# A spectral filter stage whose mixing products go to two 64-row halves, with the three recent lags summed in time

### What does this kernel compute?

```python
def _compute_spectral(u, sigma, phi, Mpp, Mpm):
    U_plus, U_minus = _stu_conv(phi, u, PADDED_SL)      # (b, sl, K=16, d)
    s = sigma ** SIGMA_POW
    out = jnp.einsum('btkd,k,kde->bte', U_plus, s, Mpp)
    return out + jnp.einsum('btkd,k,kde->bte', U_minus, s, Mpm)

def _compute_ar_u(Mu, u):                               # k_u = 3 lags
    out = jnp.zeros(u.shape[:2] + (Mu.shape[-1],))
    for i in range(3):
        ui = jnp.pad(u, ((0, 0), (i, 0), (0, 0)))[:, :sl]
        out = out + jnp.einsum('btd,de->bte', ui, Mu[i])
    return out
```

### What does the change do?

Mixing works on the two halves of the rows, each into a bank of its own, and VectorE adds the two at the copy (`join`). The recent lags leave the taps, so that both classes have 16; they are computed in time from the core's own tokens in the mixer's tail (`turn_own`, `turned_high`, `mix_recent`, `keep_recent`) and added at the copy back to time. One copy on ScalarE and one on VectorE take a whole filter tile, where there were two each; there are 2 slots of two banks where there were 3.

```diff
@@ mixer stage: VectorE
+                if t == 23:
+                    v.wait_ge(ut_high, 1)
+                    for n in range(2):
+                        at_ = slice(2 + 512 * n, 514 + 512 * n)
+                        v.tensor_tensor(ut[1][:, at_], own_turned[n], ut[0][:, at_].bitcast(F32), ALU.subtract)
+                    v.scalar_tensor_tensor(out=ut[1][:, 0:2], in0=ps_x[:, 126:128], scalar=mats.earlier, in1=ut[0][:, 0:2].bitcast(F32),
+                                           op0=ALU.mult, op1=ALU.subtract).then_inc(ut_ready, 1)
@@ mixer stage: ScalarE
+            def turned_high():
+                s_.wait_ge(ut_turned, 1)
+                for n in range(2):
+                    s_.activation(ut[0][:, 2 + 512 * n:514 + 512 * n], own_turned[n], ACT.Copy)
+                s_.activation(ut[0][:, 0:2], ps_x[:, 126:128], ACT.Copy, scale=mats.earlier).then_inc(ut_high, 1)
+            def keep_recent():
+                for n in range(2):
+                    s_.wait_ge(recent_done, n + 1)
+                    s_.activation(stu.recent[:, chunk(n)], own_turned[n], ACT.Copy)
...
+                if t == 23:
+                    turned_high()
                 for j in at(t, 23):
                     block_highs(j)
+                if t == 25:
+                    keep_recent()
@@ mixer stage: TensorE
+            def turn_own():
+                pe.wait_ge(f_ready, CONVS)
+                pe.wait_ge(u_normed_by_act, 2)
+                for i in range(OWN):
+                    pe.transpose(own_turned[i // STEP][:, HW * (i % STEP):HW * (i % STEP) + HW], un[0][:, i, :], k.ident[:, :])
+                pe.transpose(ps_x[:, 0:HW], un[1][:, OWN - 1, :], k.ident[:, :]).then_inc(ut_turned, 1)
+            def mix_recent():
+                pe.wait_ge(ut_ready, 1)
+                for n in range(2):
+                    for i in range(3):
+                        last = passes(pe.matmul, own_turned[n], [t_[:, i, :] for t_ in stu.lags],
+                                      [t_[:, 2 - i + 512 * n:514 - i + 512 * n] for t_ in ut], i == 0, i == 2)
+                    last.then_inc(recent_done, 1)
             for t in range(SLOTS):
                 conv(t)
+                if t == 22:
+                    turn_own()
+                if t == 23:
+                    mix_recent()
@@ filter stage
-KC = [FT + 2, FT + 1]
+CW = 2 * DL * FT
-    RING, SLOTS = 8, 3
+    RING, SLOTS = 8, 2
-    TW = (HB + 1) * 2 * max(KC)
+    WIDTH = DL * FT
+    TW = WIDTH + 2 * FT
+    SHARES = 0, 3, 7, 11, FT
@@ filter stage: ScalarE (VectorE's low part is changed in the same way)
-                    for s in range(2):
-                        act.wait_ge(filt_done, 2 * (n * QP + q) + s + 1)
-                        act.activation(spread(w[0], n, q, s), bank(n, q, s), ACT.Copy).then_inc(w_high, 1)
+                    act.wait_ge(filt_done, n * QP + q + 1)
+                    act.activation(spread(w[0], n, q), product(n * QP + q), ACT.Copy).then_inc(w_high, 1)
@@ filter stage: VectorE
+            def join(v, g):
+                for s in range(2):
+                    v.wait_ge(acc_copied, 2 * g + s + 1)
+                    v.tensor_tensor(outputs(g, s), sums(g, 1, s), outputs(g, s), ALU.add).then_inc(acc_joined, 1)
@@ filter stage: TensorE
+                if m >= SLOTS:
+                    pe.wait_ge(w_ready, m - SLOTS + 1)
...
             def mix(n, kk):
-                mm = passes(pe.matmul, acc[:, g % 2, 0:COLS], [x[:, kk, :] for x in mats],
-                            [x[:, n % 2, kk, :] for x in w], c == 0 and kk == 0, c == NC - 1 and kk == KC[c] - 1)
+                for step, (mh, wh) in enumerate(((0, 0), (1, 0), (0, 1))):
+                    for half in range(2):
+                        rows = slice(64 * half, 64 * half + 64)
+                        mm = pe.matmul(acc[:, g % 2, half, 0:COLS], mats[mh][rows, kk, :], w[wh][rows, n % 2, kk, :],
+                                       start=c == 0 and kk == 0 and step == 0, stop=c == NC - 1 and kk == FT - 1 and step == 2)
...
-                        kc = KC[(n - 1) % NC]
-                        for kk in range(kc * q // QP, kc * (q + 1) // QP):
+                        for kk in range(SHARES[q], SHARES[q + 1]):
                             mix(n - 1, kk)
```

More of the change, by code:

```diff
@@ L1491, in stage_mixer @@
         x_stored = [k.sem(f"s7_x{n}_stored") for n in range(2)]
+        ut = [sb(f"s7_ut_{part}", [128, 2 + OWN * HW], F32R) for part in ("high", "low")]
+        own_turned = [ps_b[:, :, :].rearrange("p i w -> p (i w)"), ps_o[:, :, :].rearrange("p i w -> p (i w)")]
+        ut_turned, ut_high, ut_ready = k.sem("s7_ut_turned"), k.sem("s7_ut_high"), k.sem("s7_ut_ready")
+        recent_done = k.sem("s7_recent_done")
         block = ctx.enter_context(nc.Block())
@@ L1865, in _ @@
                                [t_[:, chunk(n)] for t_ in ub[j % 2]]).then_inc(dft_done, 1)
-NK = FT + 2
 NC = 2
-KC = [FT + 2, FT + 1]
 DL = 2 * HB
-COFF = [2 * DL * sum(KC[:c]) for c in range(NC)]
-GW = 2 * DL * sum(KC)
+CW = 2 * DL * FT
+GW = NC * CW
 QP = 4
@@ L1889, in __init__ @@
         self.mats = StuMatrices(k, ctx, self)
-        self.me = pair("me", NK)
-        self.mo = pair("mo", NK - 1)
+        self.me = pair("me", FT)
+        self.mo = pair("mo", FT)
+        self.lags = pair("lags", 3)
+        self.recent = self.x_first[:, QP:2 * QP, :, :].rearrange("p q s d -> p (q s d)")
 class StuMatrices:
@@ L1904, in __init__ @@
         self.z4, self.t4, self.u4 = sb("s7_z4", [128, 4]), sb("s7_t4", [128, 4]), sb("s7_u4", [128, 4])
-        self.one, self.masks = sb("s7_one", [128, 2]), sb("s7_masks", [128, 4, OWN])
+        self.one, self.masks = sb("s7_one", [128, 2]), sb("s7_masks", [128, 5, OWN])
+        self.earlier = self.masks[:, 4, 0:1]
         self.sig, self.sq, self.sr, self.st = (sb(f"s7_{n}", [128, FT]) for n in ("sig", "sq", "sr", "st4"))
@@ L1935, in load_gates @@
         sp.dma_start(self.lw[:, 1, :], sub(a["gumbel"], 0, [[0, 128], [1, 4]])).then_inc(self.gates_loaded, 16)
-        sp.dma_start(self.masks[:, :, :], sub(a["masks"], 0, [[0, 128], [OWN, 4], [1, OWN]])).then_inc(self.gates_loaded, 16)
+        sp.dma_start(self.masks[:, :, :], sub(a["masks"], 0, [[0, 128], [OWN, 5], [1, OWN]])).then_inc(self.gates_loaded, 16)
     def gates(self, p):
@@ L2092, in parts @@
         stu, mut = self.stu, self.mut
-        tails = [(both(stu.me, slice(FT, FT + 2)), mut[:, 0:3:2, :]), (both(stu.mo, slice(FT, FT + 1)), mut[:, 1:2, :])]
         return [(both(stu.me, ks), self.blocked(self.load[:, 0, :])),
-                (both(stu.mo, ks), self.blocked(self.mm[:, :]))] + (tails if h else [])
+                (both(stu.mo, ks), self.blocked(self.mm[:, :]))] + ([(both(stu.lags, slice(0, 3)), mut[:, :, :])] if h else [])
     def taps(self, v):
@@ L2158, in transform @@
                 pe.wait_ge(self.copied, n - 1)
-            at, width = COFF[c] // 2, DL * KC[c]
+            at, width = CW // 2 * c, CW // 2
             pe.matmul(self.ps[:, n % 2, 0:width], self.fdft[:, co, :], self.phi[:, seg, at:at + width],
@@ L2165, in keep @@
             seg, co, c = self.STEPS[n]
-            width = DL * KC[c]
             s.wait_ge(self.done, n + 1)
-            dst = self.g[:, seg, COFF[c]:COFF[c] + 2 * width].rearrange("p (d o k) -> p d o k", o=2, k=KC[c])[:, :, co, :]
-            s.activation(dst, self.ps[:, n % 2, 0:width].rearrange("p (d k) -> p d k", k=KC[c]), ACT.Copy).then_inc(self.copied, 1)
+            dst = self.g[:, seg, CW * c:CW * c + CW].rearrange("p (d o k) -> p d o k", o=2, k=FT)[:, :, co, :]
+            s.activation(dst, self.ps[:, n % 2, 0:CW // 2].rearrange("p (d k) -> p d k", k=FT), ACT.Copy).then_inc(self.copied, 1)
     def store(self, sp, pair):
@@ L2193, in __init__ @@
         pair = lambda name, shape: [k.sb(f"{name}_{part}", shape, F32R, ctx=ctx) for part in ("high", "low")]
-        self.x, self.w = pair("s9_x", [128, XRING, QP, 2, HW]), pair("s9_w", [128, 2, max(KC), 64 * QP])
+        self.x, self.w = pair("s9_x", [128, XRING, QP, 2, HW]), pair("s9_w", [128, 2, FT, 64 * QP])
         matrices = lambda t: t.rearrange("p (n c) -> p n c", c=128)
-        x_half = [t[:, 0:2, :, :, :].rearrange("p g q s d -> p (g q s d)") for t in self.x]
-        w_half = [[t[:, h, :, :].rearrange("p k f -> p (k f)") for t in self.w] for h in range(2)]
+        x_halves = [[t[:, h:h + 2, :, :, :].rearrange("p g q s d -> p (g q s d)") for t in self.x] for h in (0, 2)]
+        w = [t[:, :, :, :].rearrange("p h k f -> p (h k f)") for t in self.w]
         self.sizes = 2 * 7, 2 * 6, 2 * TAPS
[L2200 to L2204, removed]
+        homes = x_halves[0], x_halves[1], w
+        self.bands = [[matrices(t[:, 0:128 * size]) for t in home] for home, size in zip(homes, self.sizes)]
+        mid = 2 * 4 * 4 * PADW
+        self.mid = [t[:, 2 * FT * 64 * QP - mid:].rearrange("p (u m i w) -> p u m i w", u=2, m=4, w=PADW) for t in w]
         flat = lambda t: t[:, :, :].rearrange("p k e -> p (k e)")
```

(87 more changed lines are left out.)

6 lines of the change are left out of this document (2 added, 4 removed).

### What does the profiler show before the change?

How to read it: one execution, slowest core, us unless ns; L and a number is a source line. 1 busy time by engine, 2 the same in 40 slices (tenths; PEclk the granted TensorE clock), 3 DMA queues, 4 the chain that set the end, 5 groups by cost and what they waited for, 6 DMA issues and landing times. The chain is left out here.

```text
span 705.5 us, 9746 instructions; the slowest of 8 cores (700.1 to 705.5 us)
## 1 busy us (share of the span) xinstructions
PE 511.7 (73%) x3363; PEld 377.1 (53%) x3363; DVE 466.8 (66%) x1138; ACT 324.3 (46%) x641; POOL 188.2 (27%) x311
## 2 busy tenths in 40 slices
PE   0774464997295677761273699999999974999694
PEld 0543311222255555541152588888888873777572
DVE  6979796997474687788741777777677727240268
ACT  0364104442284586931743656666566632230043
POOL 1395185885352522324500000000000000000016
PEclk9998585999597899985555699999999996999968
DMA  7697469246870000000576532222243071000001
GB/s 206 174 276 228 100 133 204 59 105 152 165 200 11 1 0 2 1 0 0 137 178 190 154 95 86 86 65 89 92 97 97 1 131 49 1 0 1 0 1 30
DMA packets 70498, 63.48 MB, mean 90 GB/s; under 512 B 12161, under 2 KB 65345, under 8 KB 68786
## 3 DMA queue, kind: packets, MB, share of 16 engines
q1 hardware_dynamic: 68642, 59.12, 32.5%
q10 hardware_dynamic: 1232, 1.64, 1.2%
q0 software_dynamic: 576, 2.10, 1.0%
HBM read 47.00 MB, written 14.40 MB: 87 GB/s over the span
## 5 line engine op out<-in xcount | busy, mean ns | idle before, releaser
L2435 DVE TENSOR_TENSOR s_w_low<-s_psw,s_w_high 128x544 fp32r<-128x544 f32 (+1 forms) x128 | 89.1, 736 | 35.7 <-ACT s_w_high L2399 35.4
L2399 ACT ACTIVATE s_w_high<-s_psw 128x544 fp32r<-128x544 f32 (+1 forms) x128 | 75.0, 635 | 44.7 <-PE s_psw L2464 43.8
L2552 POOL MEMSET stu_me_low<- 128x24 f32 x4 | 0.3, 124 | 230.2 <-POOLq L2268 230.2
L2464 PE MATMUL s_psw<-s_t_high,s_x_high 64*128 64x288 f32 (+1 forms) x256 | 46.2, 354 | 15.5 <-DVE s_t_low L2419 13.5
L148 PE MATMUL s_acc<-s_w_high,stu_me_high 128*128 128x256 f32 x144 | 43.6, 303 | 0.2 <-DVE s_w_low L2435 0.2
L148 PE MATMUL s_acc<-s_w_high,stu_mo_high 128*128 128x256 f32 x136 | 41.0, 301 | 0.0
L149 PE MATMUL s_acc<-s_w_high,stu_me_low 128*128 128x256 f32 x144 | 40.1, 279 | 0.0
L150 PE MATMUL s_acc<-s_w_low,stu_me_high 128*128 128x256 f32 x144 | 40.1, 278 | 0.0
L2464 PEld LDWEIGHTS s_psw<-s_t_high,s_x_high 64*128 64x128 f32 x256 | 25.4, 191 | 25.9 <-DVE s_t_low L2419 14.5
L2464 PE MATMUL s_psw<-s_t_high,s_x_low 64*128 64x288 f32 (+1 forms) x256 | 39.1, 298 | 0.0
L2464 PE MATMUL s_psw<-s_t_low,s_x_high 64*128 64x288 f32 (+1 forms) x256 | 38.9, 296 | 0.0
(11 more groups left out here) (467 smaller groups left out, 1576.0 us busy)
## 6 DMA issues: line engine op xcount, KB each, us to landing
s_t_low<-g_d SPq DMA_DIRECT2D x32, 162.0 KB, 2.7
s_t_low<-g_d SPq DMA_DIRECT2D x32, 153.0 KB, 2.6
xt_d<-xa SPq DMA_DIRECT2D x8, 512.0 KB, 5.2
s_x_low<-xt_d SPq DMA_DIRECT2D x7, 512.0 KB, 4.1
s_mload<-in_M_phi_plus SPq DMA_DIRECT2D x6, 512.0 KB, 7.4
s_mload<-in_M_phi_minus SPq DMA_DIRECT2D x6, 512.0 KB, 8.1
g_d<-big SPq DMA_DIRECT2D x8, 280.0 KB, 3.9
acts<-in_x SPq DMA_DIRECT2D x4, 512.0 KB, 7.3
```

What stands on the lines that cost most here:

```text
L2399: act.activation(spread(w[0], n, q, s), bank(n, q, s), ACT.Copy).then_inc(w_high, 1)
L2435: v.tensor_tensor(spread(w[1], n, q, s), bank(n, q, s), spread(w[0], n, q, s).bitcast(F32), ALU.subtract)\
L2464: mm = pe.matmul(psw[:, i % SLOTS, half, 0:2 * HB * kc], xs[xh][rows, g % XRING, q, s, :], tf[th][rows, m % RING, first:first + 2 * HB * k ...
L2552: p.memset(t[..., edge].bitcast(F32), 0.0).then_inc(padded, 1)
```

### How long did it take before?

| | before |
|---|---|
| time, median of 3 runs | 711.48 us (709.21 to 712.27) |
| profiled execution, own time | 707.3 us |
| its span, slowest core | 705.5 us |
| TensorE (PE) busy | 511.7 us, 73% |
| VectorE (DVE) busy | 466.8 us, 66% |
| ScalarE (ACT) busy | 324.3 us, 46% |
| mean granted TensorE clock of that core | 0.854 |
| PE busy, granted clock, 410 to 450 us | 39.71 of 40.00 us, 1.00 |
| PE busy, granted clock, 340 to 350 us | 0.10 of 10.00 us, 0.50 |

### Did it help?

New time over old: 0.9678, so faster.

| | before | after |
|---|---|---|
| time, median | 710.35 us (4 runs, 708.7 to 712.27) | 687.43 us (4 runs, 687.0 to 687.53) |
| ratio, 95% interval | | 0.9678 (0.9655 to 0.9701) |
| span of the profiled execution, slowest core | 705.5 us | 685.7 us |
| TensorE busy in it | 511.7 us | 483.2 us |

The kernel is 22.9 us, 3.2%, faster. Executions in which one die was granted a lower clock than the other took 715 us or more, whatever the kernel, and are left out of every figure here. Three landmarks on VectorE and ScalarE, read from each core's timeline and taken as the median of the 8 cores, show where. They are the first copy of the own tokens (start of the tail), the first low part of the spectra (start of the stage) and the first addition to the own tokens (its end).

What follows compares the result with a forecast made beforehand. TensorE was taken to set the pace in the filter-and-mix stage. Some 38 us gained there, less 6 us for stalls and 6 us in the mixer's tail, net about minus 25 us: 686 us, range 676 to 700.

Steps and rivals of the forecast that it cites:

- main term: Filter stage: no changes between 64-row and 128-row products, which take 0.42 us of a 2.59 us tile.
- The rival of 760 us: Mixing: paired halves do not overlap, 768 mixing products double at 0.12 us; about 760 us; chance of slower 0.06.
- Fewer taps and narrower filter products: Filter stage: 24 taps leave, 8 us; a tile becomes 18 pairs of 256 columns at 0.117 us.
- the tile's figure: Filter stage: a tile falls from 2.59 to 2.1 us, 0.48 us less for 64 tiles, 31 us.
- The stalls: Filter stage: 6 us taken off for waits at the copy chain and at the joins.
- the last tile's chain through both 1,024-column copies: Filter stage: from a step's last filter product through both copies 2.5 us, against about 2.45 us queued on TensorE.
- the joins: Filter stage: further place of stalls, not specified more closely, sharing the 6 us with the copy chain.
- 64 tiles at the full rate of gain: Filter stage: 0.48 us less on each of 64 tiles, 31 us.
- 38 us: Filter stage: gain before losses, 31 us from tiles plus 8 us from taps, less 1 us counted twice.
- The lags in the tail: Mixer's tail: eighteen products, nine transposes and copies queue ahead of the last segment's normalisation; much hides, 6 us charged.

### Why was the prediction right?

The forecast was 686 us (676 to 700) and the time 687.43 us. The cause was right and its main term well sized. The losses in the filter stage were put too low, by two steps that did not hold, and part of the closeness is luck.

**The main cause: TensorE no longer changes between 64-row and 128-row products.** The forecast priced this at 0.42 us a tile. With mixing alone put back on 128 rows, all else as changed, the kernel took 709.06 us against 687.43 us, so the halves carry 21.6 of the 22.9 us (20.5 us by each kernel's ratio to the one before). The stage grew from 165.6 to 184.5 us. Each of four products around a tile's filter part came 0.09 to 0.11 us late there, 0.39 us a tile. The condition for it, that two 64-row halves into two banks take as long together as one 128-row product, was read correctly from the filter products: 21 pairs took 2.48 us, 0.118 us each. The rival of 760 us, halves one after the other, fell with it. The Trainium skill, "TensorEngine Tiling (Array Packing)", section "Key Properties", has the rule that switching the tiling mode drains the engine. The late starts at every switch agree with it, and 0.39 us for the two switches of a tile is the size here; a drain as such is not seen in a trace.

**Fewer taps and narrower filter products: sized right, but much of it given back.** Forecast were 24 taps at 0.35 us, 8 us, and some 4 us from narrower products inside the tile's figure. With mixing on 128 rows and the group-boundary wait taken away, the stage took 178.1 us against 189.4 us before: 11.3 us, and 702.18 us in all against 709.30 us for the kernel before on that chip. With the boundary wait in place that stage takes 184.5 us, so 6.4 of the 11.3 us were given back.

**The stalls: the place was wrong.** The forecast took off 6 us because the last tile's chain through both 1,024-column copies (2.5 us) would outlast the queued work (2.45 us), and for the joins. It put the copies at 1.2 and 1.0 us, and they took 1.22 and 1.03 us. (In proportion to the 0.75 and 0.65 us for 576 columns that it named as its source they would be 1.34 and 1.15 us.) The chain costs some 0.2 us a step, about 3 us in all, and with the wait below taken away TensorE was busy for 119.88 of 120 us, joins included. What stopped TensorE for longer was the step behind it: at each new group it waits for the low part of all four quarters of the spectra, and VectorE makes the last quarter after the last tile's copy, 1.06 us too late. Letting each tile wait for its own quarter made all steps 8.6 to 8.7 us, where they were 8.6 and 9.8 us, and the stage 165.6 to 157.4 us. So this wait alone cost 8.2 us of the stage, and the forecast did not have it. The kernel's time went from 687.43 to 684.12 us only, in runs that spread over 6.5 us. Averaged over all cores and runs the span fell by 5.7 us, but the slowest core, which is the metric, lay further above the mean; why is open.

**The first two steps gave nothing.** The forecast counted 64 tiles at the full rate of gain, 2.4 us for each of 16 steps. The first two took 18.9 us before and 20.1 us after (medians of the 8 cores), and 18.8 us with each tile waiting for its own quarter, so 4.6 of 4.8 us are missing even there. Here TensorE waits for loads and copies, and partly runs at 1.2 GHz. Over the 20 us behind the first filter product the mean granted clock was 0.87 to 0.91 of full speed on six of the 8 cores before, and 0.68 or 0.69 on five after. Within one kernel a clock so much lower goes with some 2 us. With each tile waiting for its own quarter the one core granted 0.92 took 16.8 us, the seven with 0.64 to 0.76 took 18.5 to 19.7 us. With two copies a tile, three cores granted 0.93 took 17.0 us, five with 0.64 to 0.77 took 18.7 to 20.4 us. So about 2 us of the missing gain go with the clock. What the rest is, among the loads, the longer copy and two slots in place of three, was not separated.

In the steady part of the stage, with halves and each tile waiting for its own quarter, two steps take 17.3 us where they took 21.9 us before. That is 37 us over 16 steps, where the forecast had 38 us. The sum for the stage then closes: 38 forecast, less 8.2 for the wait at the boundaries, less 4.6 at the start, is 25 us, and 23.8 us were measured.

**The lags in the tail: right.** Forecast 6 us, measured 5.3 us (52.6 to 57.9 us). Without this work the tail took 52.8 us and the kernel 684.33 us. On the core that was followed it is not the eighteen products that cost. ScalarE waits 2.24 us for the nine transposes and then splits their result, VectorE stands idle for 5.35 us before its part, and both take up the last segment's normalisation late, the one that the exchange needs. Counted from the copy of the own tokens, VectorE's residual sums start at 12.8 us, and at 8.7 us without the lags, 4.1 us later; on ScalarE the two copies that keep the lags' result then stand 1.0 us ahead of the copies of the transform.

**The single copy a tile: neither a gain nor a need.** The forecast gave it no term of its own. With two copies a tile, one for each bank, the stage was 3.6 us shorter and the time 686.34 us, 1.1 us less, which is within the scatter of its runs.

**The closeness of the total is in part luck.** The forecast's terms add up to 38 - 6 - 6 = 26 us, which it wrote as 25. Stage and tail together gave 23.8 - 5.3 = 18.5 us. The cores also reached the tail 2.4 us earlier than before, for which the forecast had no term and no run shows a cause. The profiled execution before was itself a fast one (707.3 us, the median is 710.35 us), and so the medians differ by 22.9 us where the four stretches add up to 20.9 us.

### What carries over to other kernels?

When TensorE alternates between products on half and on all rows, measure the distance between starts across the seam: here 0.09 to 0.11 us were lost at each of four products a tile. If the bank count allows it, giving both kinds one form removed all of it, although twice as many products were issued. Once the bounding engine is faster, look again at every wait that asks for a whole set at once: a wait for four quarters where one was needed cost 8.2 us of stage, of which 3.3 us were seen in the time of the slowest core. Work moved off the bounding stage is not free if it enters in-order queues ahead of what an exchange between cores waits for.

### What did the runs show that was not expected?

- A product that follows a pause of TensorE, or a change of form, comes with 0.39 us on its record where 0.28 to 0.33 us are usual, and the next starts later than 0.12 us behind it: 0.19 us after the 1.06 us pause at 435.23, 0.22 us after a change of form at 481.12. So part of what a change of form costs looks like what any pause costs.
- "Issue" at a gap of 1.06 us was a semaphore wait all the same, on a low part of the spectra made by VectorE. The start 0.11 us after VectorE's end at 435.12 gave it away, and the gap vanished with the wait.
- Two copies of 512 columns (0.60 and 0.68 us each) end a tile sooner than one of 1,024 (1.03 and 1.22 us), since the two engines work on different banks at once (ScalarE's pair of copies ran from 450.91 to 452.00 us, VectorE's started at 451.67 us): 9.4 us for the step where it was 9.8 us.
- In one and the same kernel the granted clock at the start of the filter stage differed from core to core, 0.93 on three cores and 0.64 to 0.77 on five over 20 us, and with it the first two steps, 17.0 against 18.7 to 20.4 us.
